# Attention by 32-partition heads, single score units on the full array, max parts on GpSimd

### Which function is being tuned?

```python
h = edge_map(x)                                  # (32, 256, 256): B images, N tokens, C channels
qkv = fake_quant(h, axis=-1) @ fake_quant(qkv_w, axis=0).T + qkv_b
q, k, v = ...                                    # 16 heads of D = 16
attn = softmax(einsum('bhnd,bhmd->bhnm', fake_quant(q), fake_quant(k)) * D ** -0.5)
out = einsum('bhnm,bhmd->bhnd', attn, fake_quant(v))
oq = fake_quant(out)                             # per tensor: its min and max over all 32 images
h = layernorm(h + oq @ fake_quant(proj_w, axis=0).T + proj_b)
h = layernorm(h + moe_ffn(h))                    # 16 experts, 2 shared
```

### What was edited?

K and Q are used by 32 partitions: a head's S is two matmuls of 32 rows and 256 columns, an ST four of them, ordered so that neighbours use other partitions. In the eight slots with an ST, the two S matmuls stand among the four of the ST; `HEADS` picks for S a head whose partitions the ST doesn't use. In the eight slots with a PV, S runs over all 128 partitions from copies of Q that are zero outside one head, which two DMAs an image place. K is written by GpSimd directly. The high and low parts of the maxima move from VectorE to GpSimd, in two halves an image; transposes Z and R stand in slots 0, 4, 8 and 12; S runs 16 units ahead and not 21. For 24 of 32 images VectorE takes maximum and minimum before dividing, and the division is done for eight images at once on GpSimd. `keep_clock` adds matmuls whose results are not used at the ends of the stages and, in the first images, between them.

```diff
+HEADS = [2, 1, 0, 3, 2, 0, 1, 3, 2, 1, 0, 3, 2, 1, 0, 3]
+def keep_clock(nc, count, bank, identb, ints):
+    for _ in range(count):
+        nc.tensor.matmul(bank, identb[:, :], ints, start=True, stop=True)
...
-            LEAD = 5
+            LEAD = 16
+            WARM = 2
...
+                    def S_half(n, c, qt):
+                        r, g, j = n % 3, c // J, head_of(c)
+                        rows = slice(32 * j, 32 * j + 32)
+                        return nc.tensor.matmul(pS[c % 2][:, qt, :], Q[r][rows, g, qt * P:qt * P + P], K[r][rows, g, :],
+                                                start=True, stop=True)
+                    def S_full(n, c):
+                        S_room(n, c)
+                        pe.wait_ge(s_only[n % 2], 32 * ((n + 1) // 2))
+                        if n < WARM:
+                            busy(c)
+                        for qt in range(2):
+                            last = nc.tensor.matmul(pS[c % 2][:, qt, :], Q_only[head_of(c)][n % 2][:, c // J, qt * P:qt * P + P], K[n % 3][:, c // J, :],
+                                                    start=True, stop=True)
+                        last.then_inc(s_S, 1)
+                    def ST_part(n, g, h2, kt, j):
+                        r, rows = n % 3, slice(32 * (2 * h2 + j), 32 * (2 * h2 + j) + 32)
+                        return nc.tensor.matmul(pST[h2][:, j, kt, :], K[r][rows, g, kt * P:kt * P + P], qT[r][rows, g, :],
+                                                start=True, stop=True)
+                    def S_and_ST(ahead, c, n, g, h2):
+                        S_room(ahead, c)
+                        if n < WARM:
+                            busy(c)
+                        S_half(ahead, c, 0)
+                        ST_room(n, g, h2)
                         for j in range(2):
-                            for kt in range(2):
-                                last = nc.tensor.matmul(pST[h2][:, j, kt, :], K[r][:, g, 2 * h2 + j, kt * P:kt * P + P], qT[r][:, g, :],
-                                                        start=True, stop=True)
+                            ST_part(n, g, h2, 0, j)
+                        S_half(ahead, c, 1).then_inc(s_S, 1)
+                        for j in range(2):
+                            last = ST_part(n, g, h2, 1, j)
                         last.then_inc(s_st, 1)
...
                             k = order[slot]
                             if k % 2 == 0:
-                                ST(n, k // 4, k // 2 % 2)
-                            elif k > 3:
+                                if ahead < B:
+                                    S_and_ST(ahead, c, n, k // 4, k // 2 % 2)
+                                else:
+                                    ST(n, k // 4, k // 2 % 2)
+                            elif ahead < B:
+                                S_full(ahead, c)
+                            if k % 2 == 1 and k > 3:
                                 PV(n, k // 4 - 1, k // 2 % 2)
...
+                            if slot in (0, 8) and n > 0:
+                                R(n - 1, slot // 8)
+                            if slot == 4:
+                                Z(n, 1)
+                            if slot == 12 and n + 1 < B:
+                                Z(n + 1, 0)
...
@@ gpsimd
+                    def max_parts(n, m):
+                        maxima = nm[n % 2][:, :, 8 * m:8 * m + 8].rearrange("p q (s j) -> p q s j", s=2)
+                        pool.wait_ge(s_red, 16 * n + 8 * m + 8)
+                        if n > 0:
+                            pool.wait_ge(s_z, 2 * (n - 1) + m + 1)
+                        nc.gpsimd.tensor_scalar(part_of(0, m), maxima, 1.0, 0.0, ALU.mult, ALU.add).then_inc(s_hi, 1)
+                        pool.wait_ge(s_hi, 2 * n + m + 1)
+                        nc.gpsimd.tensor_tensor(part_of(1, m), maxima, part_of(0, m), ALU.subtract).then_inc(s_m, 1)
...
@@ vector
-                    for j, gm in first_k[:5]:
-                        nc.vector.tensor_scalar(K[0][:, gm::2, j, :], raw[0][:, 2:4, :], own[:, gm, j:j + 1], ownb[:, gm, j:j + 1],
-                                                ALU.mult, ALU.add).then_inc(s_k0, 1)
+                    nc.vector.tensor_scalar(K[0][:, 0::2, :], raw[0][:, 2:4, :], own1[:, 0:1], kone[:, 0:1],
+                                            ALU.mult, ALU.add).then_inc(s_k0, 1)
...
+                    def most(n, h):
+                        nc.vector.reduce_max(most_of[:, cols_of(n, h)], src[:, :, 0:D], AXX)
+                    def least(n, h):
+                        nc.vector.tensor_reduce(least_of[:, cols_of(n, h)], src[:, :, 0:D], AXX, ALU.min).then_inc(s_norm, 1)
```

More of the change, by code:

```diff
@@ L35 @@
 BW = 132
+DIRECT = [*range(OWN + 2), B - 2, B - 1]
+LATER = [n for n in range(B) if n not in DIRECT]
+BATCHES = [LATER[8 * b:8 * b + 8] for b in range(3)]
+HEADS = [2, 1, 0, 3, 2, 0, 1, 3, 2, 1, 0, 3, 2, 1, 0, 3]
 class Chain:
@@ L244, in _ @@
                         pool.wait_ge(s_mask, 2)
[L248 to L255, removed]
@@ L269, in low @@
+                        nc.gpsimd.memset(Tm[:, :, :, :], 0.0)
+                        nc.gpsimd.memset(ext[:, :, :], 0.0)
+                        for r in range(2):
+                            nc.gpsimd.memset(k_place[r][:, G * N:3 * G * N], 0.0)
+                        for r in range(3):
+                            nc.gpsimd.memset(V[r][:, :, :, D:D + 1], 1.0)
+                            nc.gpsimd.memset(V[r][:, :, :, D + 1:32], 0.0)
                         def low(i, a):
@@ L539, in _ @@
                                 last.then_inc(s_v[2 * a + h], 1)
+                        pe.wait_ge(s_vt, 2 * (NCH - 1))
+                        keep_clock(nc, 40, pv[0][:, :, :], identb, pint[:, :, :])
                     @block.scalar
@@ L735, in build, with head_of @@
                 "ST_done", "exp_done", "PV_done", "ot_ready", "R_done", "norm_chain", "norm_done"))
+            def head_of(c):
+                return HEADS[c]
             def attn_of(n):
@@ L747, in room @@
                         if n == 2:
-                            sp.wait_ge(s_k0, 2 * J)
+                            sp.wait_ge(s_k0, 2)
                         else:
-                            sp.wait_ge(s_ki, n - 2)
+                            sp.wait_ge(s_ki, 2 * (n - 2))
                         sp.wait_ge(s_vq, n - 1)
[L753 to L763, removed]
                     for a in range(3):
@@ L768, in _, with place @@
                         sp.wait_ge(s_vst[a], 16 * (NCH // 2))
+                    def place(n):
+                        sp.wait_ge(s_qq, 2 * n + 2)
+                        if n >= 3:
+                            sp.wait_ge(s_S, 16 * (n - 1))
+                        for j in Q_only:
+                            sp.dma_start(Q_only[j][n % 2][32 * j:32 * j + 32, :, :], Q[n % 3][32 * j:32 * j + 32, :, :]).then_inc(s_only[n % 2], 16)
                     for n in range(B):
@@ L801, in k_ints @@
                     def k_ints(n):
-                        if n > 3:
-                            pool.wait_ge(s_pl[n % 3], placed(n - 3))
-                        nc.gpsimd.tensor_scalar(ki[n % 3][:, :, :], raw[n % 2][:, 2:4, :], 1.0, -MAGIC, ALU.mult, ALU.add).then_inc(s_ki, 1)
+                        if n >= 3:
+                            pool.wait_ge(s_st, 8 * (n - 2))
+                        for gm in range(2):
+                            nc.gpsimd.tensor_scalar(K[n % 3][:, gm::2, :], raw[n % 2][:, 2:4, :], own1[:, gm:gm + 1], kone[:, gm:gm + 1],
+                                                    ALU.mult, ALU.add).then_inc(s_ki, 1)
                     def v_ints(n):
@@ L812, in v_ints, with part_of, scale_batch @@
                                                 1.0, -MAGIC, ALU.mult, ALU.add).then_inc(s_vq, 1)
[L814 to L818, removed]
+                    parts_at = Tm[:, :, :, :].rearrange("p q g c -> p (q g c)").rearrange("p (a x) -> p a x", x=2 * P)[:, :, D:D + 2 * (P - D)]
+                    parts_at = parts_at.rearrange("p a (s x) -> p a s x", s=2)
+                    def part_of(k, m):
+                        return parts_at[:, m::2, :, k:k + 32 * (J - 1) + 1:32]
+                    def max_parts(n, m):
[6 more added lines that the diff above has]
+                        nc.gpsimd.tensor_tensor(part_of(1, m), maxima, part_of(0, m), ALU.subtract).then_inc(s_m, 1)
+                    def scale_batch(b):
+                        cols = slice(256 * (b % 2), 256 * (b % 2) + 256)
+                        pool.wait_ge(s_norm, 2 * BATCHES[b][-1] + 2)
+                        nc.gpsimd.tensor_tensor(most_of[:, cols], most_of[:, cols], rden_of[:, cols], ALU.mult).then_inc(s_batch, 1)
+                        nc.gpsimd.tensor_tensor(least_of[:, cols], least_of[:, cols], rden_of[:, cols], ALU.mult).then_inc(s_batch, 1)
                     rounds(0, (0,))
@@ L827, in _ @@
                     rounds(0, (2,))
-                    rounds(1, (0, 2))
```

(173 more changed lines are left out.)

86 lines of the change are left out of this document (34 added, 52 removed).

### What does the profiler show before the change?

The page is one execution under the profiler, slowest core; times in us unless marked ns, Lnnn a source line. Parts: engine busy times, 40 slices in busy tenths (PEclk is TensorE's granted clock), DMA queues, the critical chain, the costliest instruction groups (busy, mean ns, idle before and its releaser), DMA issues. The chain is left out here.

```text
span 964.1 us, 18010 instructions; the slowest of 8 cores (959.6 to 964.1 us)
## 1 busy us (share of the span) xinstructions
PE 876.4 (91%) x6709; PEld 593.3 (62%) x6788; DVE 744.0 (77%) x1582; ACT 524.4 (54%) x671; POOL 401.5 (42%) x465
## 2 busy tenths in 40 slices
PE   4999998999908999999999999999997499999996
PEld 4989997788702444444444444444443377788775
DVE  4888887699988999999999999999994464356323
ACT  3444544788602767787778777767776122222221
POOL 3247443487743323364456443333300623223322
PEclk9999999899956999999999999999999589999999
DMA  6645551396633233323321222122100100000000
GB/s 207 214 154 174 169 166 61 132 336 249 263 134 110 73 122 123 115 80 123 126 67 54 73 78 78 47 72 76 45 6 1 45 1 1 1 1 1 22 1 23
DMA packets 35335, 92.18 MB, mean 96 GB/s; under 512 B 6576, under 2 KB 16688, under 8 KB 35120
## 3 DMA queue, kind: packets, MB, share of 16 engines
q1 hardware_dynamic: 35248, 91.03, 27.7%
HBM read 59.68 MB, written 27.26 MB: 90 GB/s over the span
## 5 line engine op out<-in xcount | busy, mean ns | idle before, releaser
L1014 DVE TENSOR_REDUCE neg_max<-pS 128x2 f32<-128x512 f32 x512 | 342.1, 685 | 25.9 <-PE pS L860 18.5
L959 ACT ACTIVATE probs<-pST,exp_scale 128x1024 f32<-128x1024 f32 x256 | 281.3, 1114 | 128.5 <-PE pST L883 124.2
L860 PE MATMUL pS<-K,Q 128*128 128x512 bf16 x435 | 171.5, 395 | 9.8 <-DVE K L1007 7.4
L897 PE MATMUL pO<-probs,V 128*32 128x256 f32 x2048 | 163.4, 391 | 3.1 <-ACT ot L966 1.5
L883 PE MATMUL pST<-qT,K 128*128 128x256 bf16 x1024 | 154.2, 274 | 8.5 <-issue 4.6
L454 PE MATMUL pc<-band_hi,gray_hi 128*128 128x260 f32 x384 | 111.3, 290 | 16.6 <-POOL gray_lo L272 13.4
L883 PEld LDWEIGHTS pST<-qT,K 128*128 128x128 bf16 x1024 | 99.8, 98 | 39.3 <-issue 3.2
L860 PEld LDWEIGHTS pS<-K,Q 128*128 128x128 bf16 x512 | 49.6, 97 | 103.7 <-DVE neg_max L1014 63.0
L454 PE MATMUL pc<-band_hi,gray_lo 128*128 128x260 f32 x384 | 110.4, 288 | 0.0
L454 PE MATMUL pc<-band_lo,gray_hi 128*128 128x260 f32 x384 | 110.4, 287 | 0.0
L1249 POOL TENSOR_TENSOR prod_lo<-raw,prod_hi 128x512 fp32r<-128x512 f32 x36 | 47.3, 1313 | 129.5 <-ACT prod_hi L1320 129.5
(11 more groups left out here) (274 smaller groups left out, 1743.2 us busy)
## 6 DMA issues: line engine op xcount, KB each, us to landing
xin<-x SPq DMA_DIRECT2D x32, 768.0 KB, 4.5
raw<-qkv_scratch SPq DMA_DIRECT2D x32, 768.0 KB, 4.4
qkv_scratch<-qk SPq DMA_DIRECT2D x16, 1024.0 KB, 5.7
qkv_scratch<-vt SPq DMA_DIRECT2D x16, 512.0 KB, 2.9
K<-k_int SPq DMA_DIRECT2D x248, 16.0 KB, 1.8
gate_raw<-gate_t SPq DMA_DIRECT2D x4, 576.0 KB, 5.4
up_raw<-up_t SPq DMA_DIRECT2D x4, 576.0 KB, 5.4
down_raw<-down_t SPq DMA_DIRECT2D x4, 576.0 KB, 5.3
```

Of the source, the lines that this page charges most:

```text
L860: nc.tensor.matmul(pS[c % 2][:, :, :], Q[r][:, g, qt * P:qt * P + P], K[r][:, g, 2 * h2:2 * h2 + 2, :], start=True, stop=True).then_inc(s_ ...
L897: last = nc.tensor.matmul(pO[32 * j:32 * j + 32, g % 2, :], V[r][:, kt, 8 * (g // 2) + 2 * j + g % 2, :], pr_[g % 2][:, j, kt, :], start=( ...
L959: nc.scalar.activation(pr_[g % 2][:, 2 * h2:2 * h2 + 2, :, :], pST[h2][:, :, :, :], ACT.Exp, scale=esc[:, 0:1]).then_inc(s_exp, 1)
L1014: nc.vector.tensor_reduce(nm[n % 2][:, qt, 4 * g + 2 * h2:4 * g + 2 * h2 + 2], pS[c % 2][:, :, :], AXX, ALU.max, negate=True).then_inc(s_r ...
```

### What were the times without the change?

| what | value |
|---|---|
| median of 3 runs | 966.31 us (966.07 to 968.09) |
| profiled execution, its own time | 965.85 us |
| its span, slowest core | 964.1 us |
| busy over the span | PE 91%, DVE 77%, ACT 54%, POOL 42% |
| 700 to 760 us, 760 to 820 us: granted clock of TensorE | 0.89, 0.83 |
| first S waits for K of the first image (VectorE, L1007) | 7.4 us |
| attention steady, mean of one: score reduce, exp, PSUM copy of ScalarE | 0.685, 1.115, 0.582 us |
| the same, VectorE: normalise, minimum, qT add, reciprocal | 0.415, 0.409, 0.420, 0.248 us |
| router and first gate group of the experts on TensorE | 5.29 and 2.76 us |
| the same for the second half of the tokens | 2.58 and 2.75 us, then 1.39 us |

### Faster or slower?

Run time went down by 4.2%.

The changed kernel takes 926.32 us (median of 4 runs, 925.7 to 928.7), the kernel before, beside it, 967.01 us: a ratio of 0.958, with a 95% interval of 0.9566 to 0.9594, so 40.7 us less. The profiled execution took 925.7 us, its span is 923.9 us. In some executions the cores of one die run longer at a lower granted clock; those are left out of every median and ratio in this document.

A forecast was written before the change was run, and what follows sets the result against it. VectorE was to set attention's pace after TensorE's relief, at 12.6 us an image: 38 us there, about 3 for the first K, 1 to 2 for the lead and 2 to 4 for the clock, sum 46; 921 us, 8 in 10 between 900 and 948.

The forecast's parts named there:

- What set the pace before: Steady attention, kernel before: TensorE sets the pace, busy 97.8 of 100 us at full clock, against VectorE's 91.4.
- The mixed slot: Attention, TensorE: if matmuls on other partitions overlap, ST with its S falls from about 0.66 to perhaps 0.30 us.
- VectorE next: Steady attention: VectorE then sets the pace, needing 12.0 to 12.2 us, with 12.6 us an image.
- The 38 us forecast for this stretch: Steady attention: an image falls from 13.82 to 12.6 us, 1.2 us times 31, 38 us.
- the first K: Outside steady attention: the first K takes one VectorE pass and not five, gaining about 3 us.
- the shorter lead: Outside steady attention: the lead is five units shorter, gaining 1 to 2 us.
- The clock at the experts: Start of the experts: a clock kept up, where the router took 5.29 us against 2.58 later, gives 2 to 4 us.
- The rival: Attention, TensorE: 32-row matmuls run one after another, an image near 14.5 us, kernel some 985 us; chance of slower 0.10.

### Why was the prediction right, and where its steps missed?

**The main cause.** The kernel got 40.7 us faster because the time of TensorE's score matmuls, which set the pace of attention, was halved in eight of an image's 16 slots. In such a mixed slot stand the scores S, whose maxima VectorE takes, and the transposed scores ST; together they take 0.33 us and not 0.66, as matmuls on three different groups of 32 partitions run at once. With the same instructions contracting over all 128 partitions, which leaves out the separation of heads, the slot took 0.67 us, an image 13.71 us, and the kernel 958.5 us, which gives back 32.2 of the 40.7 us. The image then stops at VectorE: 12.62 us, with VectorE busy 96.14 of 100 us. With the four small operations an image that cut the maxima into parts back on VectorE, the kernel took 950.8 us, 24.5 more. Both halves are needed; undoing the first, or only this part of the second, loses more than half of the gain.

**What set the pace before.** The prediction said TensorE, at 97.8 of 100 us. Right: with the matmuls' old extent restored and all of VectorE's relief in place, TensorE was busy 100 of 100 us and most of the gain was gone.

**The mixed slot.** Predicted 0.66 to 0.30 us, some 3 us an image off TensorE. Measured 0.33, so 2.6 us. Of the 0.33 some 0.1 is a border: going from matmuls of 32 partitions to others costs about that much. The prediction took the overlap from the PVs (the products with V) and named gaps of 0.1 us between kinds of matmuls only in its rival. In the changed kernel S and ST share a border, because S stands in among the STs. Where the kernel before had its ST alone cut to 32 partitions, the overlap of the STs was eaten by a border on either side, an S with its ST still took 0.64 to 0.69 us, and the kernel took 965.5 us, 0.2% less than before. That part of the change alone is worth next to nothing.

**VectorE next.** The estimate of 12.0 to 12.2 us of VectorE work and 12.6 us an image met the trace: 0.9614 of 12.62 is 12.13 us. It holds from the seventh image on; the first six, whose outputs VectorE still divides, take some 13.01 us each, and the very first of them 13.72. The 38 us forecast for this stretch came out as 31.9 from first to last reduce. The term was mis-sized by these images and by the first 16 reduces, which come 0.84 us apart, since filling matmuls stand between their scores. They came 0.69 us apart before, and do so again with the filling left out, where the very first image takes 12.39 us.

**Start and end of attention.** Predicted 3 us for the first K in one pass and 1 to 2 us for the shorter lead. VectorE's part of K did fall from 4.21 to 0.80 us, but its first reduce then waited 2.12 us, against 0.64 before, for a score whose Q GpSimd makes, and the 40 filling matmuls held the end of the qkv stage for 3 us: the stretch became 0.9 us longer. With the filling left out it took 7.8 us, 2.0 less than before. The end of attention gave 4.2 us, more than forecast.

**The clock at the experts.** Predicted 2 to 4 us from filling matmuls, with a router that no longer takes 5.29 us. The size was about right, the place wrong. From the extremes of attention to the router it took 17.1 us with the filling, 19.3 without and 19.6 before, so the filling brought 2.2 us there; but the router itself still took 5.29 us, and the granted clock stood at 0.74 from 720 to 740 us. The slowest cores show only 1.4 us from the extremes to the end, because the stretch behind the router takes 195 to 199 us depending on the core, in every one of these kernels. Over the whole kernel the filling cost time, by what it held up at the end of the qkv stage, in the first images and at the end of attention: without it the kernel took 922.9 us against 926.3.

**The rival.** That 32-row matmuls run one after another, which would have given 985 us, was refuted by the start times: three start within 0.01 us. They do so only on different partitions; with S on the partitions of one ST head the slot took 0.54 us and the kernel 941.8 us.

The terms that missed partly offset one another. The forecast had some 6 us too much for the images, 4 for the first K and 1.6 behind attention, and nearly 3 too little for the end of attention; and 3.6 us came before attention, which nothing forecast and which is partly the choice of core. The total was 5 us too much, 921 against 926.3, and that it isn't further off is in part luck.

### What carries over to other kernels?

In these traces matmuls that contract over 32 partitions run at once where neighbours use different partitions and no matmul of another shape stands between them; count the borders, not only the overlap, and mix kinds of work inside one shape. Before an engine is relieved, work out what the next one needs from its start times in a row, not from durations: that number was the gain's limit here. A filling matmul costs time wherever a stage's end waits for it; here filling paid only between attention and the router, 2.2 us.

### What was not expected of the hardware?

With every S and ST by 32 partitions, one core in 3 of 4 executions took over 1,090 us at a mean granted clock of 0.754 to 0.759. On the one with a profile TensorE's clock fell from 1.00 to 0.50 near 370 us and didn't come back for as long as attention lasted, though the records show TensorE busy 3.52 to 3.80 of every 4 us from 352 to 368 us and all the time from 372 us on. Cores 3 and 4 of the same execution, which kept 1.00, were busy 3.31 to 4.00 of every 4 us from 352 to 376 us. The Trainium skill, "TensorE: Matmul & The Clock Gate", section "Part 1: The HAM clock gate", describes two states, 1.2 and 2.4 GHz, set by how busy the array has been; the two levels are those of this trace, but the busy share of the profile doesn't tell the core that lost the clock from those that kept it, so what made the clock fall stays open. With the units over all 128 partitions in half of the slots the clock held in all 4 executions.

With the parts of the maxima back on VectorE, two of its operations of 16 columns took 0.54 and 0.73 us instead of 0.20 and 0.23 while GpSimd was writing Q. The same pair beside GpSimd's writing of K showed no such thing once (0.23 us for the second), so what they collide on stays open.
